# A new prologue for a transformer block: own PSUM banks for the turned rows and first queries, alternating banks for ten first maxima, and first scores behind the first half's maxima

### Which function is being tuned?

```python
def _attention(xq, xkv, wq, wk, wv, wo, bo):          # 16 heads of 64
    q = (xq @ wq).reshape(B, S, N_HEADS, D_HEAD)
    k = (xkv @ wk).reshape(B, T, N_HEADS, D_HEAD)
    v = (xkv @ wv).reshape(B, T, N_HEADS, D_HEAD)
    attn = softmax(einsum('bihd,bjhd->bhij', q, k) * D_HEAD ** (-0.5))
    return einsum('bhij,bjhd->bihd', attn, v).reshape(B, S, D_ATTN) @ wo + bo
h = _layernorm(x, ln1_g, ln1_b)                        # x: (2, 1024, 256)
x = _attention(h, h, sa_wq, sa_wk, sa_wv, sa_wo, sa_bo) + x
h = _layernorm(x, ln2_g, ln2_b)
x = _attention(h, cond_emb, ca_wq, ca_wk, ca_wv, ca_wo, ca_bo) + x   # cond_emb: (2, 154, 192)
h = _layernorm(x, ln3_g, ln3_b)
p = h @ ff_w1 + ff_b1
return (p[..., :1024] * gelu(p[..., 1024:])) @ ff_w2 + ff_b2 + x
```

### Which lines change?

The opening items get positions of their own, some of them past 50, so that they mix with the items of the first iteration's slot; an item that the opening holds is left out of the later lists. The transposes of the first rows go to PSUM banks 4, 5, 2 and 3 and the first queries to banks 0 and 1, where both shared banks 5, 6 and 7 with others. Of the first ten X tiles, the odd ones go to the score banks 0 and 1, the even ones stay in banks 2 and 3. The first scores wait for ten X tiles read, and X12 to X15 and M1 of the first iteration come behind them. The second half of the first normalised rows has a buffer of its own. x is loaded in pieces of half the size, the vectors are loaded from ScalarE's queue instead of SyncE's, a first square root stands at ScalarE's start, the context is turned first, and the bias rows and the later x come after the first maxima. In `affine`, the rounded part is written first, straight from the transposes.

```diff
@@ OPENING (was: whole lists, in order, ahead of everything else)
-    "sp": "x0 x1 G+ x2 v W+ b W++ c M0+ x3",
-    "pe": "v t0.0+ t0.1+ t1.0+ t1.1+ K0+ K1+ Q0+ Q1+ X0+ c0+ X1+ c1+ X2+ X3+ X4+ X5+ X6+ X7+ V0+ X8+ V1+ X9+ "
-          "X10+ X11+ V0++ X12+ M0+ X13+ V1++ X14+ X15+",
-    "dve": "n0+ n1+ z0+ v z1+ l0.0+ l0.1+ l1.0+ l1.1+ K0+ K1+ X0+ c0+ X1+ Q0+ X2+ X3+ X4+ Q1+ X5+ X6+ X7+ X8+ "
-           "X9+ c1+ X10+ C0+ X11+ X12+ M0+ X13+ X14+ X15+ C1+",
-    "act": "s0+ G+ s1+ W+ a0.0+ a0.1+ a1.0+ a1.1+ K0+ K1+ Q0+ Q1+ c0+ c1+ V0+ W++ V1+ V0++ V1++",
-    "pool": "f G+ b0+ b1+ W+ W++",
+    "sp": "x0@3.24 x1@10.22 W+@11.36 c@13.02 G+@15.88 G+++@16.14 W++@34.31 W+++@44.17 M0+@46.33 b@55.12 "
+          "x2@56.75 x3@57.11 M1+@57.41",
+    "pe": "c0+@0.04 v@1.56 t0.0+@7.23 t0.1+@8.89 t1.0+@11.04 t1.1+@12.21 K0+@16.41 K1+@18.33 Q0+@26.11 "
+          "Q1+@27.96 X0+@28.26 c1+@28.48 X1+@32.08 V0+@32.22 X2+@35.48 X3+@36.21 V1+@38.90 X4+@40.76 "
+          "X5+@43.33 V0++@43.73 X6+@44.92 X7+@45.64 V1++@46.23 X8+@46.72 X9+@48.35 M0+@48.65 X10+@50.84 "
+          "X11+@52.43 X12+@54.38 X13+@54.68 X14+@55.66 X15+@58.27 M1+@63.97",
+    "dve": "n0+@0.67 n1+@6.27 z0+@8.18 c0+@9.89 v@10.36 z1+@14.87 l0.0+@15.88 l0.1+@20.26 l1.0+@21.46 "
+           "l1.1+@23.30 K0+@23.62 K1+@23.68 Q0+@23.87 Q1+@24.34 X0+@24.91 X1+@25.32 c1+@25.58 X2+@26.98 "
+           "X3+@28.10 X4+@31.68 X5+@31.69 X6+@37.62 X7+@37.76 C0+@40.09 X8+@40.10 M0+@40.22 X9+@41.17 "
+           "X10+@41.64 X11+@42.28 X12+@51.81 X13+@58.68 X14+@59.97 X15+@62.24 C1+@68.21 M1+@69.47",
+    "act": "s0+@1.69 s1+@3.79 W+@6.47 c0+@7.57 a0.0+@11.45 a0.1+@11.57 a1.0+@17.90 a1.1+@19.28 K0+@21.92 "
+           "K1+@22.38 G+@24.65 Q0+@26.26 Q1+@32.91 c1+@36.45 W++@37.32 V0+@38.53 V1+@40.82 V0++@41.45 "
+           "V1++@53.95",
+    "pool": "f@3.61 W+@6.62 G+@34.76 W++@53.21 b0+@67.66 b1+@77.99",
...
@@ stream
-    for i, (kind, turn, a, _) in enumerate(read_order(OPENING[engine])):
-        items.append((begin(-1) + i / 1000, kind, turn - 1, a))
+    for kind, turn, a, at in read_order(OPENING[engine]):
+        items.append((begin(-1) + at, kind, turn - 1, a))
...
-                if (kind, J, a) in turned:
+                if (kind, J, a) in turned or (kind, J, a) in opened:
                     continue
@@ prep_banks
+    if kind == "Q" and J == 0:
+        return 0, 1
...
-        return ((5, 6, 7, 5) if J == 0 else (6, 7, 6, 7) if J >= 3 else (5, 5, 5, 5))[2 * a[0] + a[1]],
+        return ((4, 5, 2, 3) if J == 0 else (6, 7, 6, 7) if J >= 3 else (5, 5, 5, 5))[2 * a[0] + a[1]],
@@ block_kernel
+        def x_bank(J, a):
+
+            return SB if J == 0 and a % 2 and a < EARLY_X else XB
...
+        z_early = acc[1][:].rearrange("p h n -> p (h n)").rearrange("p (t d) -> p t d", t=4)
+        z_of = lambda q, c: z_early if (q, c) == (0, 1) else z
...
+        EARLY_X = 10
@@ X on TensorE (VectorE's X reads the same bank0)
-                after(pe, s_x_read, X0[J] + a)
+                bank0 = x_bank(J, a)
+                if J == 0 and a == 1:
+                    wait_read(pe, ("Q", 0, 0))
+                if J == 0 and a <= EARLY_X:
+                    after(pe, s_x_read, a - 1)
+                else:
+                    after(pe, s_x_read, X0[J] + a)
...
-                        mm = pe.matmul(bank(XB + h), q[r, q0:q0 + P], k_hi[r, kh * HALF:(kh + 1) * HALF], start=True, stop=True)
+                        mm = pe.matmul(bank(bank0 + h), q[r, q0:q0 + P], k_hi[r, kh * HALF:(kh + 1) * HALF], start=True, stop=True)
@@ TensorE's list, first scores
                         pe.wait_ge(s_fill, FILLS)
+                        pe.wait_ge(s_x_read, EARLY_X)
@@ centre: what the rows' buffer waits for
-                if n:
-                    back = ("t", q, (c - 1, 1)) if c else ("t", q - 1, (1, 1))
+                if n > 1:
+                    back = ("t", q, (c - 1, 1)) if c else ("t", q - 1, (0 if q == 1 else 1, 1))
@@ scalar
+            act.activation(first_root[:], eps[:], ACT.Sqrt, bias=eps[:])
+            row = 0
+            for name, n in (("ln1_g", KD), ("ln1_b", KD), ("ln2_g", KD), ("ln2_b", KD), ("ln3_g", KD), ("ln3_b", KD), ("ff_b1", 2 * KF)):
+                act.dma_start(vec_rows[row:row + n, :], io[name].rearrange("(k p) -> k p", p=P)).then_inc(s_vec, 16)
+                row += n
@@ affine
-                act.activation(psum[:, prep, :], psum[:, prep, :], ACT.Identity, scale=ln_g(L, k), bias=ln_b(L, k)).then_inc(s_hf, 1)
-                act.wait_ge(s_hf, n + 1)
...
-                act.activation(h_hi[:, k, cols], psum[:, prep, :], ACT.Copy).then_inc(s_hhi, 1)
+                act.activation(h_hi[:, k, cols], psum[:, prep, :], ACT.Identity, scale=ln_g(L, k), bias=ln_b(L, k)).then_inc(s_hhi, 1)
+                act.wait_ge(s_hhi, n + 1)
+                act.activation(psum[:, prep, :], psum[:, prep, :], ACT.Identity, scale=ln_g(L, k), bias=ln_b(L, k)).then_inc(s_hf, 1)
```

More of the change, by code:

```diff
@@ L252, in stream @@
                     items.append((begin(J) - turn * length + at, kind, J, a))
-                elif exists(kind, J) and (kind, J, a) not in opened:
+                elif exists(kind, J):
                     raise ValueError(f"{engine}: {kind} {J} {a} is not in the opening")
@@ L282, in prep_banks @@
     if kind == "t":
-        return ((5, 6, 7, 5) if J == 0 else (6, 7, 6, 7) if J >= 3 else (5, 5, 5, 5))[2 * a[0] + a[1]],
+        return ((4, 5, 2, 3) if J == 0 else (6, 7, 6, 7) if J >= 3 else (5, 5, 5, 5))[2 * a[0] + a[1]],
     return ()
 def prep_uses(order):
-    uses, count = {}, {5: 0, 6: 0, 7: 0}
+    uses, count = {}, dict.fromkeys(range(8), 0)
     for token in order:
@@ L406, in block_kernel @@
         std = sb("std", [P, 8])
+        first_root = sb("first_root", [P, 1])
         m_part = sb("m_part", [P, 2, 2, 4, 2])
@@ L449, in block_kernel @@
         s_bias_in = sem("biases_loaded")
-        s_x = [sem(f"x_loaded{n}") for n in range(NBLK)]
+        s_x = [sem(f"x_loaded{n}") for n in range(2 * NBLK)]
         s_ctx = sem("context_loaded")
@@ L472, in block_kernel @@
         s_half = sem("first_turn_done")
-        s_free = {bank: sem(f"prep_free{bank}") for bank in (5, 6, 7)}
+        s_free = {bank: sem(f"prep_free{bank}") for bank in range(8)}
         s_hi = sem("hi_ready")
@@ L555, in load_x @@
             def load_x(n):
[L556 to L563, removed]
+                for i in range(2):
+                    t = 4 * n + 2 * i
+                    sp.dma_start(xr[:, t:t + 2, :], io["x"].rearrange("b (t p) d -> p (b t) d", p=P)[:, t:t + 2, :]).then_inc(s_x[2 * n + i], 16)
             def load_biases():
@@ L623, in _ @@
                     load_x(a)
-                elif kind == "v":
-                    load_vectors()
                 elif kind == "b":
@@ L826, in turn_vectors @@
             def turn_vectors():
-                pe.wait_ge(s_const, 1)
                 pe.wait_ge(s_vec, 16 * 7)
@@ L833, in turn_h @@
                 prep = prep_of(("t", q, a))
-                if q == 0 and c == 0 and k == 0:
-                    pe.wait_ge(s_const, 1)
                 pe.wait_ge(s_z, 2 * q + c + 1)
@@ L838, in turn_h @@
                 for t in range(4):
-                    mm = pe.transpose(psum[:, prep, t * P:(t + 1) * P], z[:, t, k * P:(k + 1) * P], ident[:])
+                    mm = pe.transpose(psum[:, prep, t * P:(t + 1) * P], z_of(q, c)[:, t, k * P:(k + 1) * P], ident[:])
                 mm.then_inc(s_prep, 1)
@@ L888, in down @@
                 mm.then_inc(s_y, 1)
+            pe.wait_ge(s_const, 1)
             for kind, J, a in ORDER["pe"]:
@@ L934, in row_stats @@
                 n = 2 * q + c
-                if L == 0:
-                    dve.wait_ge(s_x[2 * b + c], 16)
-                else:
+                if L:
                     J = PAIRS * (q - 1) - 1
@@ L941, in row_stats @@
                 for t in range(4):
+                    if L == 0 and t % 2 == 0:
+                        dve.wait_ge(s_x[4 * b + 2 * c + t // 2], 16)
                     op = dve.bn_stats(out=stats[:, t, :], in_=xr[:, 8 * b + 4 * c + t, :])
@@ L955, in centre @@
                 dve.wait_ge(s_rstd, n + 1)
-                if n:
-                    back = ("t", q, (c - 1, 1)) if c else ("t", q - 1, (1, 1))
+                if n > 1:
+                    back = ("t", q, (c - 1, 1)) if c else ("t", q - 1, (0 if q == 1 else 1, 1))
                     wait_prep(dve, back)
                 for t in range(4):
-                    op = dve.tensor_scalar(z[:, t, :], xr[:, 8 * b + 4 * c + t, :], mv[:, 4 * c + t, 0:1], std[:, 4 * c + t:4 * c + t + 1], ALU.subtract, ALU.mult)
+                    op = dve.tensor_scalar(z_of(q, c)[:, t, :], xr[:, 8 * b + 4 * c + t, :], mv[:, 4 * c + t, 0:1], std[:, 4 * c + t:4 * c + t + 1], ALU.subtract, ALU.mult)
                 op.then_inc(s_z, 1)
@@ L967, in h_low @@
                 cols = slice(b * SEQ + c * HALF, b * SEQ + (c + 1) * HALF)
-                dve.wait_ge(s_hhi, n + 1)
```

(4 more changed lines are left out.)

### Where does the old version spend its time?

The page is one execution under the profiler, slowest core; times in us unless marked ns, Lnnn a source line. Parts: engine busy times, 40 slices in busy tenths (PEclk is TensorE's granted clock), DMA queues, the critical chain, the costliest instruction groups (busy, mean ns, idle before and its releaser), DMA issues.

```text
span 1342.8 us, 23607 instructions
## 1 busy us (share of the span) xinstructions
PE 1274.2 (95%) x9481; PEld 796.9 (59%) x9481; DVE 895.4 (67%) x1217; ACT 607.8 (45%) x836; POOL 821.1 (61%) x444
## 2 busy tenths in 40 slices
PE   4589999999999999999999999998999999989998
PEld 3445656656656655656656645555566555548887
DVE  3647876766766767776766764388888888755533
ACT  3145455345445445455445444445555455333432
POOL 2067788787787777788777777764665464441000
PEclk9799999999999999999999999999999989989999
DMA  3000000000000000000000000002100110000000
GB/s 89 17 20 13 1 21 13 1 21 13 2 21 13 1 21 13 1 21 13 1 21 13 1 18 8 18 26 84 30 21 20 30 49 23 10 5 1 16 17 32
DMA packets 34290, 25.49 MB, mean 19 GB/s; under 512 B 2743, under 2 KB 34183, under 8 KB 34183
## 3 DMA queue, kind: packets, MB, share of 16 engines
q1 hardware_dynamic: 34183, 23.99, 6.0%
HBM read 21.62 MB, written 2.10 MB: 18 GB/s over the span
## 4 chain that ended last, share of the span: by engine, by line
PE 91%; DVE 5%; ACT 2%; issue 1%; POOL 1%; DMA 0%; DVEq 0%; ACTq 0%; POOLq 0%
PE psum L788 23%; PE psum L674 21%; PE psum L804 21%; PE psum L657 9%; PE psum L756 6%; PE psum L813 5%; PE psum L886 3%; DVE m_part L988 1%; PE psum L762 1%; PE psum L771 1%; PE psum L839 1%; DVE z L960 1%; ACT probs L1178 1%; DVE psum L1016 1%; DVE stats L942 1%
## 5 line engine op out<-in xcount | busy, mean ns | idle before, releaser
L1178 ACT ACTIVATE probs<-psum 128x1024 f32<-128x1024 f32 (+1 forms) x320 | 327.8, 1024 | 452.7 <-PE psum L788 448.3
L1301 POOL TENSOR_TENSOR acc<-acc,probs 128x1024 f32<-128x1024 f32 x192 | 458.0, 2385 | 85.3 <-ACT probs L1178 80.3
L988 DVE TENSOR_REDUCE m_part<-psum 128x2 f32<-128x1024 f32 x256 | 312.4, 1220 | 105.9 <-PE psum L756 103.1
L1016 DVE RECIPROCAL psum<-psum 128x128 f32<-128x128 f32 x256 | 230.5, 937 | 40.2 <-PE psum L813 40.2
L804 PE MATMUL psum<-probs,val 128*64 128x512 f32 x1024 | 254.0, 603 | 0.0
L1301 POOL TENSOR_TENSOR acc<-probs 128x1024 f32<-128x1024 f32 (+1 forms) x64 | 152.9, 2389 | 130.0 <-ACT probs L1178 128.5
L804 PEld LDWEIGHTS psum<-probs,val 128*64 128x64 f32 x1024 | 76.4, 136 | 97.0 <-issue 84.1
L756 PE MATMUL psum<-k_hi,q_hi 64*128 64x512 f32 x512 | 114.2, 442 | 17.6 <-DVE m_part L988 17.0
L788 PE MATMUL psum<-row_max,minus 64*128 64x512 f32 (+1 forms) x640 | 127.2, 391 | 0.0
L788 PE MATMUL psum<-q_hi,k_hi 64*128 64x512 f32 x512 | 112.9, 436 | 8.1 <-ACT probs L1178 8.1
L756 PEld LDWEIGHTS psum<-k_hi,q_hi 64*128 64x128 f32 x512 | 48.7, 186 | 103.7 <-DVE m_part L988 71.8
(11 more groups left out here) (140 smaller groups left out, 2275.6 us busy)
## 6 DMA issues: line engine op xcount, KB each, us to landing
xr<-in_x SPq DMA_DIRECT2D x4, 512.0 KB, 4.5
wv_raw<-in_L_xattn_sa_wv SPq DMA_DIRECT2D x8, 256.0 KB, 3.2
wqk_raw<-in_L_xattn_sa_wq SPq DMA_DIRECT2D x16, 128.0 KB, 2.8
wqk_raw<-in_L_xattn_sa_wk SPq DMA_DIRECT2D x16, 128.0 KB, 2.6
wo_raw<-in_L_xattn_sa_wo SPq DMA_DIRECT2D x16, 128.0 KB, 2.0
wqk_raw<-in_L_xattn_ca_wq SPq DMA_DIRECT2D x16, 128.0 KB, 2.4
wo_raw<-in_L_xattn_ca_wo SPq DMA_DIRECT2D x16, 128.0 KB, 2.6
probs<-in_L_xattn_ff_w SPq DMA_DIRECT2D x8, 256.0 KB, 3.8
```

What stands on the lines that cost most here:

```text
L988: dve.tensor_reduce(m_part[:, half, :, t, kh], psum[:, XB:XB + 2, :], AX.X, ALU.max).then_inc(s_x_read, 1)
L1016: dve.reciprocal(part, part).then_inc(s_recip, 1)
L1178: act.activation(probs[buffer_of(J, u)][0:plan.ks, :, :], psum[0:plan.ks, SB:SB + 2, :], ACT.Exp, scale=SCALE).then_inc(s_exp, 1)
L1301: pool.tensor_tensor(total, last if kt == 1 else total, now, ALU.add).then_inc(s_acc, 1)
```

### How fast was the old version?

| what | value |
|---|---|
| time, median of 3 runs | 1346.59 us (1342.78 to 1349.01) |
| the profiled execution: time, span | 1344.55 us, 1342.8 us |
| TensorE (PE) busy | 1274.2 us, 95% of the span |
| VectorE (DVE) busy | 895.4 us, 67% |
| GpSimd (POOL) busy | 821.1 us, 61% |
| ScalarE (ACT) busy | 607.8 us, 45% |
| chain that ended last | PE 91%, DVE 5%, ACT 2%, issue 1%, POOL 1% |
| PE busy in the first four of 40 slices, in tenths | 4, 5, 8, 9 |
| granted PE clock in the same slices, in tenths | 9, 7, 9, 9 |

### What was predicted before the run?

TensorE sets the pace in steady iterations, so an earlier start of the first scores moves all later work forward: 20 us earlier, 4 us given back, net 16 us, giving 1331 us, between 1324 and 1338.

### What happened to the run time?

The edit saved 1.7% of the run time.

The changed kernel takes 1324.99 us (median of 4 runs, 1323.36 to 1326.29) against 1347.17 us before (4 runs, 1342.78 to 1349.01). The ratio is 0.9833, with a 95% interval from 0.9813 to 0.9852: 22 us less, between 20 and 25. The profiled execution took 1326.29 us with a span of 1324.5 us.

A forecast was written before the change was run, and what follows sets the result against it.

The forecast's parts named there:

- The norm: Serial chain before the first scores: 1.28 us table load leaves, second half's rows skip a 2.02 us wait; 2 us saved.
- The queries: First queries no longer wait 2.10 us for the keys' banks and TensorE keeps its clock; 3 us saved.
- The maxima: First maxima tiles: reduction alone sets the pace, 1.23 instead of 2.12 us; about 8 us saved, less 2 for value projections.
- The tiles behind the first scores: Six of sixteen maxima tiles no longer precede the first scores: some 11 us, 2 of them lost to the maxima's transfer.
- What is given back: First slot: four maxima tiles and two GpSimd bias additions fall into it, with short waits between tiles; 4 us lost.
- The fear that the clock stays at 0.62 in the maxima: Value projections between the first maxima tiles would cost some 5 us more at that clock.
- The fear that the waits spread over the first slots and eat the lead: Late maxima and bias additions upset the first slots' order, about 1354 us; slower by over 0.5% had chance 0.02.

### Why was the prediction right, and where it was wrong?

**The main cause.** The kernel became 22 us faster because the first scores, from which on TensorE is nearly full, start at 43.55 instead of 66.78 us: they wait for a shorter serial chain on TensorE, ScalarE and VectorE. Three edits carry it: with the queries' own banks, the second bank pair for the first maxima and the late placing of four maxima tiles undone together, the kernel took 1343.5 us against 1346.7 us before and 1325.0 with the change. So all but about 3 us of the gain is theirs. The forecast of 1331 us (1324 to 1338) had the direction and the mechanism right and was 6 us too careful.

**The norm: 2 us forecast, 0.4 to 1.6 us found, and not by the table load.** The step was that a table load of 1.28 us leaves the chain and that the second half's rows no longer wait 2.02 us for TensorE. The load left, but the rows are normalised from 8.56 us on in both kernels, because VectorE takes the second half's statistics first and waits for that half of x until 6.49 us. The second half's rows lost their wait and start at 11.49 instead of 13.08 us. From the first normalised rows to the rest of the keys the kernel before took 17.52 us, and seven traces with the new norm 15.89 to 17.14. Whether that reaches the keys hangs on x: their rest comes 0.3 to 1.9 us earlier than before in five of the seven, and later (26.30 and 26.85 against 26.08 us) in the two in which the first rows start at 9.7 us. The Trainium skill ("ScalarE: Activation LUTs", What ACT_TABLE_LOAD costs) gives 1283 ns for the load itself, and the 1.28 us of this trace agree; that price says nothing about whether it is on the path.

**The queries: 3 us forecast, 3.8 us by the banks.** With the queries back in the keys' banks, VectorE waited 5.71 instead of 1.93 us for them, and the stretch from the keys' rest to the first reduction took 8.20 instead of 4.41 us. The step was right.

**The maxima: 6 us forecast, 7.8 us found.** One tile's matmuls, wait and reduction took turns at 2.12 us before; with two bank pairs the reductions stand 1.15 us apart (four in 4.61 us). The 2 us taken off for the value projections between the tiles were wrong: at the higher clock the projections fit beside the reductions, and VectorE waits at most 0.29 us for a tile there. With one bank pair again the first ten reductions took 5.7 us longer. The Trainium skill ("PSUM — Partial Sum Buffer", Summary: rules for kernel authors) says to target a different bank when PSUM is read while a matmul runs, and this case shows what it is worth when the reader is the slower side.

**The tiles behind the first scores: 9 us forecast, 11.3 us found.** With four tiles put ahead again, 7.8 us came back between the tenth reduction and the first exp. With all three edits undone that stretch still took only 13.21 us, against 16.50 before. The kernel before had two more things between its last tile and the first exp: the next iteration's key projections (3.15 us, from 63.63 to 66.78 us), and behind the scores the rounding of these keys and exp's table load, 1.5 us from 67.87 to 69.38 us. With the edits undone the projections stand between the tiles and the load in a wait, less 1.3 us that slower matmuls and tiles take back. The forecast had counted neither; in the changed kernel the load is still there, and the first exp comes 1.1 us behind its scores.

**What is given back: 4 us forecast, 4.25 us found, for another reason.** The step named the late tiles' waits and two bias additions on GpSimd. Both were still there when two waits of TensorE in the first slot were filled with useless matmuls, and nothing was given back: 15.49 us from first to sixth exp, 15.69 before and 19.94 with the change. What cost the time is TensorE's clock. Behind waits of 1.32 us it fell to its lower level twice, eight matmuls of the values' product took 3.35 instead of 1.94 us, and the matmuls behind the two waits together 11.25 instead of 6.79 us. The size of this term was luck: a second trace of the same kernel lost 2.78 us, and traces with the same late tiles and other parts undone 1.1 and 1.3 us. What the late tiles would cost with the clock up is not separated here, as the kernel before also ran matmuls at the lower clock in that stretch (0.63 us a pair from 72.0 to 74.6 us).

**The fear that the clock stays at 0.62 in the maxima** did not come true: it was 1.00 from 29.0 to 43.5 us, where the first ten tiles are reduced. Value and key projections now stand between the tiles; that they keep the clock up is likely and not shown, for with the same order it was 0.91 with one bank pair and 0.72 with all three edits undone (34 to 52 us).

**The fear that the waits spread over the first slots and eat the lead, for about 1354 us,** did not come true either: from the second iteration's first exp (99.02 us) to 752 us the lead stays between 19.31 and 19.37 us.

**The rest of the miss.** The terms sum to 23.6 us up to the first exp instead of 20, and after the loss to 19.3 instead of 16. The traces end 18.3 us apart, the medians 22. The profiled execution of before, at 1344.55 us, lies 2.6 us below the median of its runs (1342.78 to 1350.10 in all). Of the 20 later runs of the kernel before, those up to 1345.2 us had a mean granted clock of 0.983 to 0.986, and those from 1346.4 us on 0.978 to 0.981. A second set of runs of the changed kernel gave a ratio of 0.9846, a gain of 18 to 23 us. The way from the 231st to the last exp differs by up to 3.7 us between traces (392.0 to 395.7). So what remains is within what single executions differ by. How much each of the three edits is worth alone is known to some 3 or 4 us: 5.7, 7.8 and 3.8 us by their stretches (second bank pair, late tiles, queries' banks), 6.1, 6.9 and 5.3 us by the medians of the time.

### What carries over to other kernels?

Ahead of the first full iteration there is no earlier work to hide in, so a prologue is worth reordering by what the first full stage waits for, and only that; whatever the second half needs can go behind it. A producer and a consumer that take turns on one buffer should get a second one wherever a bank is still unused at that time, as the score banks are before the first scores. Take the saving of each step from the stretch where it lies, and compare several traces before one trusts a difference of 1 or 2 us: here the clock and the arrival of x moved marks by that much.

### What did the runs show of the hardware?

TensorE's clock fell in the middle of dense work: behind two waits of 0.30 and 1.32 us, one soon after the other, pairs of matmuls went from 0.40 to 0.63 us, that is, from the higher of the clock's two levels (2.4 GHz) to the lower (1.2 GHz). In one trace with two such places filled with 1.2 us of matmuls each the granted clock was 1.00 from 34 to 64 us, and 4.45 us of a 20 us stretch hung on that. Whether useless work is worth its time is open: the times of the kernels with and without it don't differ clearly, and in two of four traces without it the clock held behind the first of the two places.

Where the clock falls or rises differs between executions of one kernel. The keys' second turn ran at 0.41 us a pair in one trace of the changed kernel and at 0.66 us in another; the first exp came at 45.82 and 47.87 us, of which 1.15 us are a later transfer of x and 0.9 us the clock. The Trainium skill ("TensorE: Matmul & The Clock Gate", What's actually happening) says that the warm-up varies from run to run at a kernel's start; these traces agree, and show the same for falls later on.
